# A sorted mixture of experts and its neighbours: register loads in eights, later rows gathered inside the next stage, scales and a normalisation moved

**Profiler page.** One profiled execution on the slowest core, in us unless ns is written; L12 is line 12 of the kernel. 1 busy time (PEld: TensorE's weight loads), 2 busy tenths in 40 slices (PEclk: granted clock), 3 DMA queues, 4 the chain that ended last, 5 costly groups with the idle time before them and its releaser, 6 DMA issues. The chain is left out here.

```text
span 721.5 us, 10415 instructions
## 1 busy us (share of the span) xinstructions
PE 582.2 (81%) x3228; PEld 370.2 (51%) x3228; DVE 466.9 (65%) x842; ACT 341.1 (47%) x614; POOL 376.8 (52%) x547
## 2 busy tenths in 40 slices
PE   4997999999999988957149997521889989976885
PEld 2663334434434347645039985420557676853553
DVE  4877788888888127477615541644384657479894
ACT  3454588888888853426016652300413122013564
POOL 9757667686454306547600005475041627176797
PEclk9997699999999979997559997855899999998999
DMA  8579926899953058112235645232000000000001
GB/s 273 152 252 254 215 36 85 192 289 232 264 205 146 1 196 329 16 51 98 85 87 162 189 133 200 66 86 73 0 1 1 0 1 0 1 1 8 30 30 50
DMA packets 46958, 81.03 MB, mean 112 GB/s; under 512 B 6364, under 2 KB 23520, under 8 KB 46144
## 3 DMA queue, kind: packets, MB, share of 16 engines
q1 hardware_dynamic: 35960, 60.12, 24.8%
q0 software_dynamic: 9120, 18.42, 13.3%
q10 hardware_dynamic: 1832, 1.90, 1.3%
HBM read 41.50 MB, written 38.80 MB: 111 GB/s over the span
## 5 line engine op out<-in xcount | busy, mean ns | idle before, releaser
L762 DVE TENSOR_REDUCE mx<-ps_f 128x2 f32<-128x1024 f32 x128 | 148.8, 1218 | 27.7 <-PE ps_f L678 26.5
L866 ACT ACTIVATE prob<-ps_s 128x512 f32<-128x512 f32 x256 | 135.6, 604 | 28.8 <-PE ps_s L696 17.2
L696 PE MATMUL ps_s<-q_stacks,k_stacks 53*128 53x512 f32 x256 | 90.8, 455 | 1.2 <-ACT prob L866 1.1
L1186 POOL DMA_INDIRECT back<-sorted_y,back_i x32 | 31.6, 987 | 96.1 <-DMA sorted_y<-own_y 80.2
L696 PEld LDWEIGHTS ps_s<-q_stacks,k_stacks 53*128 53x128 f32 x256 | 41.4, 189 | 60.1 <-ACT prob L866 39.7
L678 PE MATMUL ps_f<-k_stacks,q_stacks 53*128 53x512 f32 x256 | 66.7, 486 | 6.7 <-DVE mx L762 4.5
L705 PE MATMUL ps_o<-prob,vst 128*32 128x512 f32 x512 | 70.6, 626 | 1.2 <-ACT prob L866 0.9
L790 POOL TENSOR_TENSOR q_stacks<-minus,q_stacks 128x1024 fp32r<-128x1024 f32 x16 | 38.1, 2379 | 33.7 <-ACT minus L857 31.9
L678 PEld LDWEIGHTS ps_f<-k_stacks,q_stacks 53*128 53x128 f32 x256 | 29.4, 200 | 32.7 <-DVE mx L762 29.0
L1177 POOL DMA_INDIRECT sorted_x<-qs,row_i x32 | 32.9, 1027 | 24.2 <-DVE row_i L1597 14.8
L2096 ACT ACTIVATE qs<-ps_SC,nmax 128x512 f32<-128x512 f32 x16 | 11.0, 688 | 59.7 <-DVE nmax L1977 59.7
(11 more groups left out here) (346 smaller groups left out, 1459.3 us busy)
## 6 DMA issues: line engine op xcount, KB each, us to landing
sorted_x<-zeros SPq DMA_DIRECT2D x9, 2048.0 KB, 7.5
own_x<-sorted_x SPq DMA_DIRECT2D x40, 128.0 KB, 2.1
sorted_y<-own_y SPq DMA_DIRECT2D x40, 128.0 KB, 1.8
k_stacks<-room_k POOLq DMA_DIRECT2D x18, 256.0 KB, 5.9
q_stacks<-room_q POOLq DMA_DIRECT2D x18, 256.0 KB, 6.1
up<-in_up SPq DMA_DIRECT2D x10, 256.0 KB, 6.5
x<-in_x SPq DMA_DIRECT2D x4, 512.0 KB, 10.9
ctx_raw<-in_ctxTC SPq DMA_DIRECT2D x4, 512.0 KB, 7.0
```

Source lines behind the costliest of these rows:

```text
L696: pe.matmul(ps_s[n % 3][:, :], ks[rows(h), 2 * s + pair, kt * P:(kt + 1) * P], qs[rows(h), 2 * s + pair, :], start=True, stop=True).then_i ...
L762: dve.tensor_reduce(mx[:, f % 2, qt, 2 * pair:2 * pair + 2], ps_f[n % 2][:, :, :], AX_X, ALU.max).then_inc(used, 1)
L866: act.activation(prob[:, kt % 2, j, :], ps_s[n % 3][:, :], ACT.Exp, scale=SCALE)\
L1186: pool.indirect_dma_start(own["back"][t % (T // 2)][:, c, :], None, sorted_y, offset(back_i, c, t))\
```

**Old kernel.**

| | us |
|---|---|
| median of 3 runs | 720.28 (719.51 to 984.21) |
| the profiled execution | 723.49 |
| its span | 721.5 |
| TensorE, VectorE, ScalarE, GpSimd busy | 582.2, 466.9, 341.1, 376.8 |

**Task.**

```python
x = x + tanh(g_xattn[0]) * attention(layernorm(x), ctx)            # 16 heads, rope
x = x + tanh(g_ffn[0])   * moe(layernorm(x))                       # 8 experts, top 2, and a shared one
x = x + tanh(g_xattn[1]) * coattention(layernorm(x), ctx)
x = x + tanh(g_ffn[1])   * bit_ffn(layernorm(x))                   # weights of -1, 0, 1; rows rounded to 8 bits

# moe: every chosen expert's row, times that expert's mean weight, plus the shared one
for e in range(8):
    wmean = (topw * (topi == e)).sum() / max((topi == e).sum(), 1)
    out = out + where((topi == e).any(-1), mlp(xf, e) * wmean, 0)
out = out + mlp(xf, shared)

# coattention
Sim = (c @ w1)[:, :, None] + (q @ w2)[:, None, :] + (c * w3) @ q.T + b
A = softmax(Sim, axis=2)
hc_bar = softmax(Sim.max(axis=2), axis=1) @ c
out = concat([c, A @ q, c * (A @ q), c * hc_bar]) @ W_qv + b_qv
```

**Change tried.** The two tables of registers are read eight entries at a time in place of one. The first half's places and rows come ahead of other work on TensorE and VectorE. In the experts' stage GpSimd gathers only tiles 0 to 5, and VectorE adds only batch 0; the other ten tiles have buffers of their own and are gathered in coattention, where VectorE adds batch b + 1 behind the row maxima of batch b, and GpSimd works out its statistics behind the reduction over partitions of batch b. In the last stage, a batch's scales move out of it into the end of coattention, another's ahead of the first hidden tile, and the last batch's normalisation goes from VectorE to ScalarE.

```diff
+def gather_rows(pool, a, moe, tiles):
+
+    for t in tiles:
+        for c in range(2):
+            pool.indirect_dma_start(moe["back"][t][:, c, :], None, a["sorted_y"],
+                                    bass.IndirectOffsetOnAxis(moe["row"][:, c, t:t + 1], 0))\
+                .then_inc(moe["gathered"][t // QT], 16)
+
+
+def combine_rows(dve, per, moe, norm, b):
+
+    x_sb, combined = per["x"], moe["combined"]
+    dve.wait_ge(moe["gathered"][b], 16 * 2 * QT)
+    for c in range(2):
+        for t in range(b * QT, (b + 1) * QT):
+            last = dve.scalar_tensor_tensor(out=x_sb[:, t, :], in0=moe["back"][t][:, c, :],
+                                            scalar=moe["weights"][:, c, t:t + 1], in1=x_sb[:, t, :],
+                                            op0=ALU.mult, op1=ALU.add)
+        last.then_inc(combined, 1)
+        dve.wait_ge(combined, 2 * b + c + 1)
+    for t in range(b * QT, (b + 1) * QT):
+        dve.bn_stats(per["st"][:, t, :], x_sb[:, t, :]).then_inc(norm["stats_done"], 1)
+
+
...
+        back_i, weights = moe["row"], moe["weights"]
...
         h_done, hhigh_done, h_ready, h_used = sem("h_done"), sem("hhigh_done"), sem("h_ready"), sem("h_used")
         y_half0, y_half1, yT_done, y_used = sem("y_half0"), sem("y_half1"), sem("yT_done"), sem("y_usedE")
         block = ctx.enter_context(nc.Block())
+
+        def loaded(engine, which, most_value):
+
+            values = []
+            for lo in range(0, BLOCKS, 8):
+                values += nc.values_load_multi_w_load_instructions(
+                    table_i[0:1, which, lo:lo + 8], [engine], min_val=0, max_val=most_value,
+                    skip_runtime_bounds_check_because="the table is clamped, and counts end below its last region")[1]
+            return values
...
@@ -1133,7 +1165,7 @@
             sp.dma_start(small["bsim"][:, :], a["bsim"].to_broadcast([P, 1])).then_inc(small["in"], 16)
             sp.dma_start(small["bqv"][:, :], a["bqv"].to_broadcast([P, D])).then_inc(small["in"], 16)
             sp.wait_ge(table_ready, 1)
-            at = [sp.value_load(table_i[0:1, 1, j:j + 1], min_val=0, max_val=ROWS_ALL // BLOCK - 1) for j in range(BLOCKS)]
+            at = loaded(mybir.EngineType.SP, 1, ROWS_ALL // BLOCK - 1)
 
             def load(j):
                 if j > 3:
...
@@ -1178,16 +1210,8 @@
             pool.wait_ge(back_ready, 1)
             for i in range(3):
                 pool.wait_ge(block_out[i], 32 * ((PAIRS - 1 - i) // 3 + 1))
-            for b in range(B):
-                if b > 1:
-                    pool.wait_ge(combined, 2 * (b - 1))
-                for t in range(b * QT, (b + 1) * QT):
-                    for c in range(2):
-                        pool.indirect_dma_start(own["back"][t % (T // 2)][:, c, :], None, sorted_y, offset(back_i, c, t))\
-                            .then_inc(gathered[b], 16)
-                if b > 1:
-                    batch_statistics(pool, per, next_norm, b - 2)
-            batch_statistics(pool, per, next_norm, B - 2)
+            gather_rows(pool, a, moe, range(0, QT + 2))
+            batch_statistics(pool, per, next_norm, 0)
 
         @block.tensor
         def _(pe):
...
@@ -1332,8 +1356,8 @@
             router(2)
             router(3)
             gate_up(0)
+            places(0)
             turned_logits(1)
-            places(0)
             gate_up(1)
             project(0)
             places(1)
@@ -1350,7 +1374,7 @@
             project(SH * FRONT - 1)
             y_transposes(FRONT - 1)
             pe.wait_ge(table_ready, 1)
-            expert = [pe.value_load(table_i[0:1, 0, j:j + 1], min_val=0, max_val=E - 1) for j in range(BLOCKS)]
+            expert = loaded(mybir.EngineType.PE, 0, E - 1)
             pe.wait_ge(y_used, 2 * FRONT)
             pe.wait_ge(wsplit, NX)
             pe.wait_ge(dsplit, 3)
...
@@ -1557,10 +1581,12 @@
                 ins.then_inc(step_done, 1)
                 dve.wait_ge(step_done, count[0])
 
-            def logit_half(half):
+            def logits_copied(half):
                 rows = slice(2 * HPAD * half, 2 * HPAD * (half + 1))
                 dve.wait_ge(lgT_done, 2 * half + 2)
                 dve.tensor_copy(lgT[rows, :], ps_lgT[rows, :]).then_inc(lgT_copied, 1)
+
+            def logits_added(half):
                 dve.wait_ge(lg_done, half + 1)
                 for b in (2 * half, 2 * half + 1):
                     last = dve.tensor_tensor(logits[:, b * QT:(b + 1) * QT, :], ps_lg[:, :, HPAD * b:HPAD * b + E],
...
@@ -1636,30 +1662,19 @@
                 link(dve.tensor_reduce(row[:, :, :], picked[:, :, :, :], AX_X, ALU.add))
                 dve.tensor_copy(back_i[:, :, :], row[:, :, :]).then_inc(back_ready, 1)
 
-            def combine(b):
-                dve.wait_ge(gathered[b], 16 * 2 * QT)
-                dve.wait_ge(y_used, 2 * b + 2)
-                for c in range(2):
-                    for t in range(b * QT, (b + 1) * QT):
-                        last = dve.scalar_tensor_tensor(out=x_sb[:, t, :], in0=own["back"][t % (T // 2)][:, c, :],
-                                                        scalar=weights[:, c, t:t + 1], in1=x_sb[:, t, :],
-                                                        op0=ALU.mult, op1=ALU.add)
-                    last.then_inc(combined, 1)
-                    dve.wait_ge(combined, 2 * b + c + 1)
-                for t in range(b * QT, (b + 1) * QT):
-                    dve.bn_stats(per["st"][:, t, :], x_sb[:, t, :]).then_inc(next_norm["stats_done"], 1)
-
             low_w(0)
             dve.tensor_copy(tri[:, :, :], c32[:, C_TRI:C_TRI + E * E].rearrange("p (e f) -> p e f", f=E))
             normalise_late(dve, per, norm, B - 1, late)
             low_x(0)
             dve.wait_ge(small_in, 16)
-            logit_half(0)
+            logits_copied(0)
+            logits_added(0)
             low_w(1)
             ranks(0)
-            logit_half(1)
+            logits_copied(1)
+            rows(0)
             low_d(0, E, NX)
-            rows(0)
+            logits_added(1)
             ranks(1)
             hidden(0)
             low_h(0)
...
@@ -1719,12 +1734,10 @@
                 if m % SH and m // SH > FRONT:
                     residual(m // SH - 1)
                 low_h(m)
-            combine(0)
-            combine(1)
             keep_y(B - 1)
             residual(B - 1)
-            combine(2)
-            combine(3)
+            dve.wait_ge(y_used, 2 * B)
+            combine_rows(dve, per, moe, next_norm, 0)
...
@@ -1827,9 +1840,8 @@
 
             batch(0, 0, False, False)
             after_first()
-            with eng.Fori(0, (B - 2) // 2) as pair:
-                for v in range(2):
-                    batch(2 * pair + v + 1, (v + 1) % 2, True, False)
+            for b in range(1, B - 1):
+                batch(b, b % 2, True, False)
             batch(B - 1, (B - 1) % 2, True, True)
 
         @block.tensor
...
@@ -1950,11 +1962,13 @@
             batches(pe, batch, weight_sums)
             for q in range(QT):
                 features(B - 1, (B - 1) % 2, q)
+            idle_products(pe, ps_S[0][:, 0:P], id32, 5)
 
         @block.vector
         def _(dve):
             def normalise(b, v):
 
+                dve.wait_ge(norm["steps"], 5 * (b + 1))
                 for q in range(QT):
                     n = b * QT + q
                     dve.tensor_scalar(e[:, v, q, :], x_sb[:, ds(n, 1), :].rearrange("p o d -> p (o d)"),
...
@@ -2042,6 +2056,8 @@
                 updated(0)
                 for q in range(1, QT):
                     maximum(b, q)
+                if not last:
+                    combine_rows(dve, per, moe, norm, b + 1)
                 sim_maxima(b)
                 sum_inverses(b)
                 updated(1)
...
@@ -2061,7 +2077,6 @@
                     transposed(b + 1, 1 - v, 0)
                 updated(3)
                 context_transposed(b, v, 3)
-            dve.wait_ge(norm["steps"], 5)
             normalise(0, 0)
             dve.wait_ge(w_in, 16 * 4)
             dve.wait_ge(ctx_in, 16 * 3)
@@ -2073,11 +2088,12 @@
                    .then_inc(wstat_step, 1)
                 dve.wait_ge(wstat_step, 1)
                 dve.reciprocal(wstat[:, 3:6], wstat[:, 0:3]).then_inc(wstat_step, 1)
-                dve.wait_ge(norm["steps"], 5 * B)
             batches(dve, batch, weight_means)
             dve.tensor_scalar(early["gd"][:, 0:1], wstat[:, 2:3], per["gates"][:, 3:4], 1.0 / 127.0, ALU.mult, ALU.mult)
             batch_scales(dve, early, ffn, xn, wstat, 0)
-            for q in range(QT):
+            residual(B - 1, 0)
+            batch_scales(dve, early, ffn, xn, wstat, 1)
+            for q in range(1, QT):
                 residual(B - 1, q)
 
         @block.scalar
...
@@ -2111,7 +2127,7 @@
         @block.gpsimd
         def _(pool):
             pool.memset(ones[:, :], 1.0).then_inc(ones_ready, 1)
-            batch_statistics(pool, per, norm, B - 1)
```

(52 more changed lines are left out.)

**Outcome.** Change in run time: -1.3%.

The changed kernel takes 711.8 us in the median of four runs (709.7 to 717.9). Against the runs of the kernel before that were made with it the ratio is 0.9866, with a 95% interval of 0.9818 to 0.9915: some 1.3% faster, and outside the range of 689 to 711 that was forecast. One run of the kernel before took 984.2 us; the ratios compare fast runs alone. The profiled execution took 717.9 us, its span is 716.0 us.

A forecast was written before the change was run, and what follows sets the result against it. Bounds: TensorE's register reads ahead of the expert blocks and VectorE's four batches of adds at the stage's end. Gains of 8 + 21 - 12 (returned in coattention) + 4 (last stage) = 21 us give 699 us, between 689 and 711.

The forecast's parts named there:

- Registers: Ahead of the expert blocks: 40 registers read in eights take about 5 us, the scatter becomes the bound; 6 us gained, perhaps 2 more.
- the last 2 us: Start of the expert blocks: perhaps 2 us more gained because the first rows, and with them the scatter, come sooner.
- The end of the experts' stage: VectorE's adds there: with one batch left in place of four, the join comes at 479.5 instead of coattention at 500.37; 21 us gained.
- The last stage: VectorE loses 3.07 us of normalisation and about 2 of scales, half of which moves into coattention's end; 4 us gained.
- I charge 4 us a batch, 12 in all: Coattention: three batches of 4.8 us of VectorE between row maxima and reduction, statistics before the next normalisation; 12 us lost.
- the ten tiles of gathers should fall into GpSimd's idle time: Coattention: the ten moved tiles of gathers should fit where GpSimd is idle; no separate price given.
- The statistics: Coattention: GpSimd's statistics stand right before the next normalisation; no separate price beside the 4 us a batch.
- The rival named in the forecast: Coattention: gathers, statistics and adds all on its chain, about 50 us lost, time near 735 us; slower by over 2%: 0.04.

**Why the prediction was near in what it gained and wrong in what came back.**

The main cause of the small outcome: the work moved out of the experts' stage came back in coattention almost whole. The stage of the experts got 32.6 us shorter, coattention 29.2 us longer. With the gathers, adds and statistics put back into the experts' stage, and the rest of the change kept, coattention took 143.0 us in place of 171.4, and the kernel took 713.1 us against 711.8, with intervals that overlap nearly whole. What is left, 1.3%, comes from reading the registers in eights and from the last stage.

- Registers: the forecast was 8 us, 6 from reading them in eights, with the scatter as the new bound, and 2 from the first rows coming sooner. TensorE began its first block 65.4 us into the stage in place of 74.1, and its wait ended with the load's landing. With the registers alone changed, the experts' stage was 8.3 us shorter, and the kernel 4.3 us faster by the medians. The size in the stage was right, the last 2 us by luck. The forecast took the first load, at 361.09 before, to wait for the scatter; it waited for SyncE's own register reads. The load came 2.5 us closer behind the last scatter, and the first block 6.3 us closer behind the load. The earlier first rows did not bring the last scatter sooner: it started 60.1 us into the stage, and 59.9 before. How long the loads in eights take, put at 5 us, no profile shows; they ended no wait.
- The end of the experts' stage: 21 us were forecast for three batches of adds less, and 24.7 us came: from the first gather to coattention it took 38.5 us in place of 63.2. The adding began at 459.1 in a stage that started 3.3 us later. Gone with the adds are VectorE's waits for gathers of batches 2 and 3, 2.44 and 8.76 us. Right in mechanism, a little low in size.
- The last stage: 4 us were forecast, net of what moved into coattention. The stage fell from 79.0 to 73.5 us and coattention's end grew by 1.5. The size was right, and VectorE was busy 5.5 us less in the stage (64.7 to 59.1), as the forecast had it. But TensorE's granted clock there was 0.97 in place of 0.93, and five products without use ahead of the stage were part of the change. No run separates these from the scales and the normalisation.
- Coattention, where the step failed: "I charge 4 us a batch, 12 in all; the ten tiles of gathers should fall into GpSimd's idle time." It cost 29.2 us, of which the moved rows are 28.4. The page before shows GpSimd busy for 0 to 7 tenths of the slices there, so it had idle time, but not where the gathers were put. Between the last product of batch 1 and the reduction over partitions of batch 2 the engine already worked without a gap, and VectorE waited 2.5 us for it. Eight gathers of 1.26 us at the head of that queue made this stretch 7.9 us longer. With four tiles gathered ahead of batch 0's reduction, where GpSimd had stood idle for 13.95 us, and the last four behind batch 0, so that none stood in that queue, this stretch was 9.5 us shorter and the kernel took 704.2 us.
- The statistics were named as standing right before the next normalisation, and had no price of their own. GpSimd's first operation behind a reduction started 7.3 to 7.5 us after the reduction did, so the mean and deviation that the next batch is normalised with came late: VectorE waited 4.46 and 4.77 us for those of batches 1 and 3. Without those of batches 1 to 3 the kernel took 704.6 us, 7.2 less, and two batches were 4.5 and 6.0 us shorter.
- The adds, on which the charge of 4 us a batch was based, were seen to cost 4.3 us, once. Behind the operations that release the reduction, in place of ahead of them, they left batch 0 4.3 us shorter, the other batches no shorter, and the time at 710.0 us. At the other reductions GpSimd came later than VectorE, by 1.3 us at batch 1's and by 10.0 at batch 2's.

Taken together, coattention's 29.2 us are 4.2 to the first reduction (the adds), 9.9 to the second, 7.9 to the third (gathers), 5.8 to the fourth (statistics) and 1.5 behind it (put down to the scales; 0.9 of it stood with the rows put back as well). At the second, GpSimd's statistics and gathers and VectorE's adds end within 1.3 us of each other: leaving out the statistics gave 4.5 us back, leaving out the eight gathers 3.3, and how the 9.9 divide stays open. So does what TensorE's clock has in it: after 3.2 us with 0.4 us of products, in which VectorE waited for the statistics of batch 1, the granted clock was 0.52 of full speed for 10.5 us (near the lower of its two levels, 1.2 of 2.4 GHz), and four products took 2.07 us that took 1.10 before. From the first reduction to the second it was 0.87 in the mean, in place of 1.00. The rival named in the forecast, that gathers, statistics and adds all lie on the chain and the time is near 735 us, had the mechanism for gathers and statistics and too high a price: the gathers cost about 11 us of the 25 it charged.

**What to carry to other kernels.**

An engine's idle time over a stage says nothing of whether a moved operation is free; look at the one stretch of its queue where it will stand, and at who waits for what comes behind. An engine that runs in order makes every later release wait, so put moved transfers where its queue last waited for another engine, and leave the stretch alone in which others wait for it. When a tail is cut by moving its work into the next stage, compare the sum of both stages before believing the shorter one.

**What the runs showed of the hardware.**

Forty registers read one by one held TensorE for 25.05 us, about 0.63 us each; SyncE's queue issued its first load 24.9 us after the table that its forty come from was ready. Read eight at a time they no longer ended any wait that the profile shows.

The reduction over partitions is 0.39 us in GpSimd's record, but it took about 13 us of the engine's time: when GpSimd came from other work, the record began 5.8 to 6.3 us after that work ended, and the next operation came 6.7 to 7.7 us after the record's end. Each of the four comes with two changes of the engine's configuration in the trace (instructions of the changed kernel, with their count and the ns of the shortest, median and longest):

```profile
L2141 POOLq MODIFY_POOL_CONFIG  x8: 6/12/32, 476.8 to 612.4; - x8
L2141 POOL PARTITION_ALL_REDUCE z<-z x4: 386/387/390, 490.8 to 618.1; - x4
```

The Trainium skill's page "GPSIMD Engine Reference", section "Instruction dispatch", says that the first call of a freshly loaded routine pays for loading its code, about 6 us behind such a change and with no instruction of its own in the profile. The 5.8 to 6.3 us ahead of the record agree with that in size; that the 7 us behind it are the way back to the ordinary operations is a guess, and no run here took either away.

VectorE's adds of batch 2 ran beside GpSimd's rounding of weights and took 5.29 us. In the kernel with the last eight gathers taken out, the same eight adds ran while GpSimd had no operation in the profile (510 to 522), and took 3.37 us:

```profile
521.51 5.29 DVE L1064 SCALAR_TENSOR_TENSOR x<-back,back_weights,x 128x256 f32<-128x256 f32 x8
517.38 3.37 DVE L1064 SCALAR_TENSOR_TENSOR x<-back,back_weights,x 128x256 f32<-128x256 f32 x8
```

The Trainium skill's page "GPSIMD Engine Reference", section "Key points", says that GpSimd shares its interfaces to SBUF with VectorE, and that it contends with VectorE's instructions that have two inputs in SBUF, among others. These adds have two (`back` and `x`); the trace agrees, with 1.9 us for eight adds.
